# Scores in blocks of four banks instead of units of three, and three tiles of the first head group scored from moved float32r halves

**Profiler page.** One profiled execution on the slowest core, in us unless ns is written; L12 is line 12 of the kernel. 1 busy time (PEld: TensorE's weight loads), 2 busy tenths in 40 slices (PEclk: granted clock), 3 DMA queues, 4 the chain that ended last, 5 costly groups with the idle time before them and its releaser, 6 DMA issues.

```text
span 85.3 us, 1891 instructions; the slowest of 8 cores (84.6 to 85.3 us)
## 1 busy us (share of the span) xinstructions
PE 75.8 (89%) x782; PEld 35.5 (42%) x782; DVE 39.7 (47%) x116; ACT 68.7 (81%) x67; POOL 19.8 (23%) x40
## 2 busy tenths in 40 slices
PE   2977768599999999999989799999999999999960
PEld 1324312223233343232443355554555556567950
DVE  4888999999910000031030269510315606629650
ACT  1968608999999999999998899999998997901620
POOL 5567030082899991000000000000000000000030
PEclk9999999999999999999999999999999999999999
DMA  0948200288896975000000000000000000000004
GB/s 2 210 70 163 76 0 12 27 96 171 137 146 151 141 179 79 0 0 0 4 8 0 0 0 0 8 0 0 0 8 0 0 0 0 8 0 0 0 0 123
DMA packets 3803, 3.87 MB, mean 45 GB/s; under 512 B 1472, under 2 KB 2896, under 8 KB 3792
## 3 DMA queue, kind: packets, MB, share of 16 engines
q1 hardware_dynamic: 3360, 3.39, 21.7%
q10 hardware_dynamic: 432, 0.33, 1.9%
HBM read 1.09 MB, written 0.26 MB: 16 GB/s over the span
## 4 chain that ended last, share of the span: by engine, by line
PE 73%; ACT 7%; DVE 7%; DMA 5%; issue 3%; POOL 2%; SPq 0%; DVEq 0%; ACTq 0%
PE psum L622 34%; PE psum L603 14%; PE psum L544 9%; ACT E L480 7%; PE psum L674 5%; DMA X<-in_x 5%; PE psum L677 3%; POOL rstd L414 2%; PE psum L638 2%; PE psum L663 1%; DVE o_sb L994 1%; PE psum L652 1%; PE psum L670 1%; DVE XT L880 1%; DVE XN L820 1%
## 5 line engine op out<-in xcount | busy, mean ns | idle before, releaser
L480 ACT ACTIVATE E<-psum 128x1536 f32<-128x1536 f32 (+3 forms) x49 | 57.4, 1269 | 2.1 <-PE psum L603 1.7
L622 PE MATMUL psum<-E,V 128*32 128x256 f32 (+1 forms) x440 | 34.0, 421 | 0.6 <-DVE o_sb L994 0.5
L622 PEld LDWEIGHTS psum<-E,V 128*32 128x32 f32 x440 | 11.2, 109 | 14.1 <-issue 6.1
L603 PE MATMUL psum<-QT,KT 32*128 32x256 f32 (+1 forms) x160 | 15.7, 360 | 0.1
L603 PEld LDWEIGHTS psum<-QT,KT 32*128 32x128 f32 x160 | 8.4, 182 | 14.6 <-ACT E L480 8.4
L450 POOL TENSOR_TENSOR y<-projected,X 128x256 f32<-128x256 f32 x1 | 0.7, 721 | 49.3 <-ACT projected L492 49.3
L544 PE MATMUL psum<-Q_with_shift,K 32*128 32x512 f32 x56 | 8.0, 640 | 1.5 <-ACT E L480 1.2
L503 PE MATMUL psum<-warm 128*128 128x512 bf16 x17 | 5.9, 493 | 1.5 <-DVE warm L790 1.5
L1022 DVE COPY uT<-psum 16x512 f32<-16x512 f32 x1 | 0.7, 679 | 13.9 <-PE psum L646 13.9
L480 ACT ACTIVATE E<-psum,shift_all 128x512 f32<-128x512 f32 (+1 forms) x2 | 2.1, 1112 | 3.2 <-PE psum L709 3.2
L544 PEld LDWEIGHTS psum<-Q_with_shift,K 32*128 32x128 f32 x56 | 2.2, 182 | 5.4 <-ACT E L480 4.9
(11 more groups left out here) (113 smaller groups left out, 77.9 us busy)
## 6 DMA issues: line engine op xcount, KB each, us to landing
KT<-KS SPq DMA_DIRECT2D x6, 256.0 KB, 4.8
QT<-QS SPq DMA_DIRECT2D x6, 128.0 KB, 4.9
X<-in_x SPq DMA_DIRECT2D x2, 128.0 KB, 3.4
X<-in_x ACTq DMA_DIRECT2D x2, 128.0 KB, 3.6
w_fc<-in_L_ffn_w_fc SPq DMA_DIRECT2D x1, 256.0 KB, 4.2
w_proj<-in_L_ffn_w_proj SPq DMA_DIRECT2D x1, 256.0 KB, 4.6
out<-y SPq DMA_DIRECT2D x1, 128.0 KB, 1.8
out<-y SPq DMA_DIRECT2D x1, 64.0 KB, 1.7
```

The costliest lines, as they stand in the source:

```text
L480: nc.scalar.activation(E[:, at:at + banks, columns], scores[:, :, columns], ACT.Exp, bias=shift_all[:, 0:1] if n < UNSHIFTED else 0.0).the ...
L603: last = nc.tensor.matmul(bank(bank_of(s))[:, width * i:width * (i + 1)], KT[rows, g - 1, P * jt:P * (jt + 1)], QT[rows, g - 1, P * q[0]:P ...
L622: last = nc.tensor.matmul(o_bank[VW * h:VW * (h + 1), columns], V[:, jt, HG * g + h, :], E[:, at, width * i + of_unit.start:width * i + of ...
```

**Starting point.**

| | us |
|---|---|
| median of 3 runs (lowest to highest) | 87.04 (86.84 to 87.11) |
| profiled execution | 86.97 |
| its span, slowest of 8 cores | 85.3 |
| TensorE matmul busy | 75.8 (89%) |
| ScalarE busy | 68.7 (81%) |
| exponentials (L480), busy | 57.4 |
| values matmuls (L622), busy | 34.0 |
| scores of the later groups (L603), busy | 15.7 |

**Reference program.**

```python
def _L0_attn_ref(inputs, rotation_params, entangle_params):   # 16 heads of 8 channels
    x = inputs.reshape(B, T, 16, 8).transpose(0, 2, 1, 3)
    q = x * rotation_params[None, :, None, :]
    k = x * entangle_params[None, :, None, :]
    scores = jnp.einsum('bhid,bhjd->bhij', q, k) / np.sqrt(8)
    out = jnp.einsum('bhij,bhjd->bhid', jax.nn.softmax(scores, axis=-1), x)
    return out.transpose(0, 2, 1, 3).reshape(B, T, 128)

def _L0_ffn_ref(x, fast_b, w_fc, w_proj, u, v, gate):          # ternary weights, hidden 512
    h = _bitlinear(x, w_fc) + gate * (x @ v.T @ fast_b.T @ u.T)
    r = jnp.maximum(h, 0.0)
    return _bitlinear(r * r, w_proj)

x = x + _L0_attn_ref(_layernorm(x), ...)     # x: (4, 1024, 128)
x = x + _L0_ffn_ref(_layernorm(x), ...)
```

**Change tried.** Units of three banks become whole blocks of four. A block is scored by four matmuls side by side for each of its tiles, and its exponential is two instructions of two banks (block 0: one bank and three; the last block: four instructions of two banks and half of the columns). The blocks after block 0 go round a ring of six banks, and block b + 1 is scored once the first two banks of block b are done. Tiles 5 to 7 of the first group are scored from float32r halves, which six more DMAs, ahead of the others, move into `KT0` and a further place of `QT`. Values of blocks 0 to 2 are cut in halves, values of later blocks come one block after their exponential, and the other work stands behind other blocks; the hidden layer's two halves become four chunks.

```diff
-UNIT_BANKS = 3
-BUFFERS = 2
+ROUNDED_FROM = 5
-FIRST_RING, FIRST_AT, RING = 7, 6, UNIT_BANKS * BUFFERS
-E_BANKS = 21
+FIRST_RING, FIRST_AT, RING = 7, 6, 6
+E_BANKS = 20
...
+def block_banks(b):
+    if b == 0:
+        return first_banks(TILES)
+    return [(HG * (b - 1) + h) % RING for h in range(HG)]
...
-EXPS += [(bank_of(unit[0]), UNIT_BANKS, slot_of(unit[0]), columns, TILES + u + 1) for u, unit in enumerate(UNITS)
-         for columns in ([slice(0, HALF)] if u < LAST_UNIT else [slice(0, QW), slice(QW, HALF)])]
+EXPS += [(block_banks(b)[h], 2, block_slots(b)[h], columns, TILES + b + 1) for b in range(1, len(BLOCKS))
+         for columns in ([slice(0, HALF)] if b < LAST_BLOCK else [slice(0, QW), slice(QW, HALF)]) for h in (0, 2)]
+def exps_of_blocks(b):
+    return FIRST_EXPS[TILES] + (0 if b == 0 else len(first_runs(TILES)) + 2 * (b - 1))
...
-OUT_AT = [12, 23]
+OUT_AT = [10, 17]
 LOW_RANK_AT = [4, 6, 8, 9]
+PIECES_OF_BLOCKS = 3
-PIECES = [(0, None)] + [(jt, half) for jt in range(1, TILES) for half in range(QN)]
+PIECES = [(0, 0, None)] + [(0, jt, half) for jt in range(1, TILES) for half in range(QN)]
+PIECES += [(1, b, half) for b in range(PIECES_OF_BLOCKS) for half in range(QN)]
 BEHIND_TILE = [0, 1, 1, 2, 1, 2, 2]
-BEHIND_FIRST_UNIT, BEHIND_RING = 1, 2
-BEHIND_UNIT = {0: 2, 2: 1}
-W_AT = [16, 20]
-FFN_T_AT = 25
-FFN_H_AT = [27, 29]
+BEHIND_BLOCK = [2, 2, 2, 3, 3]
+W_AT = [13, 15]
+FFN_T_AT = 18
+FFN_H_AT = [19, 20, 21, 22]
...
+            def move_first(rows, places):
+                for i, n in ((0, 1), (1, 2), (3, 1)):
+                    c = D * HEADS[0][i]
+                    sp.dma_start(rows[QUAD_ROWS * i:QUAD_ROWS * (i + n), :].bitcast(F32), places[c:c + n * D, :, :].bitcast(F32)).then_inc(s_moved[0], 16)
             sp.wait_ge(s_ks, 1)
+            move_first(KT0, KS[:, :, P * ROUNDED_FROM:T])
+            sp.wait_ge(s_qs, 1)
+            move_first(QT[:, 0, :], QS)
             move(KT, KS, range(0, GP))
-            sp.wait_ge(s_qs, 1)
             move(QT, QS, range(0, GP))
...
+            def score_rounded(jt):
+                for h in range(HG):
+                    rows, at = slice(QUAD_ROWS * h, QUAD_ROWS * (h + 1)), P * (jt - ROUNDED_FROM)
+                    last = nc.tensor.matmul(bank(first_banks(jt)[h]), KT0[rows, at:at + P], QT[rows, 0, :],
+                                            start=True, stop=True, tile_position=(QUAD_ROWS * h, 0))
+                return last
...
+            def score(b):
+                G, tiles = BLOCKS[b]
+                g, q = OUTPUTS[G]
+                width = width_of(G)
+                if tiles[0] == 0:
+                    pe.wait_ge(s_moved[g], 16 * 2 * GP)
+                for i, jt in enumerate(tiles):
+                    for h in range(HG):
+                        rows = slice(QUAD_ROWS * h, QUAD_ROWS * (h + 1))
+                        last = nc.tensor.matmul(bank(block_banks(b)[h])[:, width * i:width * (i + 1)],
+                                                KT[rows, g - 1, P * jt:P * (jt + 1)], QT[rows, g, P * q[0]:P * q[0] + width],
                                                 start=True, stop=True, tile_position=(QUAD_ROWS * h, 0))
                 last.then_inc(s_S, 1)
...
-                score_quad(jt + 1, Q0S).then_inc(s_S, 1)
+                if jt + 1 == ROUNDED_FROM:
+                    pe.wait_ge(s_moved[0], MOVES_OF_FIRST)
+                (score_quad(jt + 1, Q0S) if jt + 1 < ROUNDED_FROM else score_rounded(jt + 1)).then_inc(s_S, 1)
                 first_values(BEHIND_TILE[jt])
...
+            for b in range(len(BLOCKS)):
+                pe.wait_ge(s_E, exps_of_blocks(b) + 1)
+                if b < LAST_BLOCK:
+                    score(b + 1)
+                if b + 1 < len(BEHIND_BLOCK):
+                    first_values(BEHIND_BLOCK[b + 1])
+                other_work(b)
+                if b > PIECES_OF_BLOCKS:
+                    G, tiles = BLOCKS[b - 1]
+                    pe.wait_ge(s_E, exps_of_blocks(b))
+                    for jt in tiles:
                         pv(G, jt)
+            G, tiles = BLOCKS[LAST_BLOCK]
+            for i, jt in enumerate(tiles):
+                pe.wait_ge(s_E, exps_of_blocks(LAST_BLOCK) + 2 * (i + 1))
+                pv(G, jt)
```

More of the change, by code:

```diff
@@ L49 @@
 VALUES = D + 1
+MOVES_OF_FIRST = 16 * 2 * 3
+ROUNDED_FROM = 5
 VALUES_AT = [VALUES * (g % 2) for g in range(GROUPS)]
@@ L109 @@
           for jt in range(0, TILES, OWN // width_of(G))]
[L110 to L125, removed]
@@ L128, with block_slots @@
-EXPS = [(first_banks(jt)[run[0]], len(run), first_slots(jt)[run[0]], slice(0, HALF), jt + 1) for jt in range(TILES) for run in first_runs(jt)]
+LAST_BLOCK = len(BLOCKS) - 1
+def block_banks(b):
+    if b == 0:
+        return first_banks(TILES)
+    return [(HG * (b - 1) + h) % RING for h in range(HG)]
+def block_slots(b):
+    return first_slots(TILES + b)
+EXPS = [(first_banks(jt)[run[0]], len(run), first_slots(jt)[run[0]], slice(0, HALF), jt + 1)
+        for jt in range(TILES + 1) for run in first_runs(jt)]
@@ L135 @@
+def exps_of_blocks(b):
+    return FIRST_EXPS[TILES] + (0 if b == 0 else len(first_runs(TILES)) + 2 * (b - 1))
 PLACES = {(0, jt, h): (first_slots(jt)[h], 0) for jt in range(TILES) for h in range(HG)}
-PLACES.update({(G, jt, h): (slot_of(HG * b + h), i) for b, (G, tiles) in enumerate(BLOCKS)
+PLACES.update({(G, jt, h): (block_slots(b)[h], i) for b, (G, tiles) in enumerate(BLOCKS)
                for i, jt in enumerate(tiles) for h in range(HG)})
 UNSHIFTED = len(first_runs(0))
-OUT_AT = [12, 23]
+OUT_AT = [10, 17]
@@ L195, in build @@
         QM = sb("QM", [P, OT, HG, D, PLACES_OF_CHANNEL])
+        KT0 = sb("KT0", [P, T - P * ROUNDED_FROM], F32R)
         KT = sb("KT", [P, GROUPS - 1, T], F32R)
-        QT = sb("QT", [P, GROUPS - 1, OWN], F32R)
+        QT = sb("QT", [P, GROUPS, OWN], F32R)
         E = sb("E", [P, E_BANKS, HALF])
@@ L278, in build @@
         s_ks, s_qs = sem("s_k_places"), sem("s_q_places")
-        s_moved = [sem(f"s_operands_moved{g}") for g in range(1, GROUPS)]
+        s_moved = [sem(f"s_operands_moved{g}") for g in range(GROUPS)]
         s_vz = sem("s_values_cleared")
@@ L369, in move @@
                     c, at = D * HEADS[1 + g][2 * i], 2 * QUAD_ROWS * i
-                    sp.dma_start(rows[at:at + 2 * QUAD_ROWS, g, :].bitcast(F32), places[c:c + 2 * D, :, :].bitcast(F32)).then_inc(s_moved[g], 16)
+                    rows_of_group = rows[at:at + 2 * QUAD_ROWS, g + rows.shape[1] - (GROUPS - 1), :]
+                    sp.dma_start(rows_of_group.bitcast(F32), places[c:c + 2 * D, :, :].bitcast(F32)).then_inc(s_moved[g + 1], 16)
+            def move_first(rows, places):
+                for i, n in ((0, 1), (1, 2), (3, 1)):
+                    c = D * HEADS[0][i]
+                    sp.dma_start(rows[QUAD_ROWS * i:QUAD_ROWS * (i + n), :].bitcast(F32), places[c:c + n * D, :, :].bitcast(F32)).then_inc(s_moved[0], 16)
             sp.wait_ge(s_preset, 1)
             sp.wait_ge(s_ks, 1)
+            move_first(KT0, KS[:, :, P * ROUNDED_FROM:T])
+            sp.wait_ge(s_qs, 1)
+            move_first(QT[:, 0, :], QS)
             move(KT, KS, range(0, GP))
-            sp.wait_ge(s_qs, 1)
             move(QT, QS, range(0, GP))
@@ L568, in maxima @@
                 pe.wait_ge(s_xc[1], 1)
-                for moved in s_moved:
+                pe.wait_ge(s_moved[0], MOVES_OF_FIRST)
+                for moved in s_moved[1:]:
                     pe.wait_ge(moved, 16 * 2 * GP)
@@ L579, in maxima @@
                                     rows = slice(QUAD_ROWS * h, QUAD_ROWS * (h + 1))
-                                    q, k = QT[rows, g - 1, P * t:P * (t + 1)], KT[rows, g - 1, HALF * half:HALF * (half + 1)]
+                                    q, k = QT[rows, g, P * t:P * (t + 1)], KT[rows, g - 1, HALF * half:HALF * (half + 1)]
                                 made(nc.tensor.matmul(aux_ps, q, k, start=True, stop=True, tile_position=(rows.start, 0)))
-                    pe.wait_ge(m_max, g + 1)
+                    if g == 0:
+                        pe.wait_ge(m_max, 1)
+                        for t in range(OT):
+                            last = nc.tensor.transpose(aux_ps[:, P * t:P * (t + 1)], QM0[:, t, :], ident[:, :])
+                        made(last)
@@ L584, in maxima @@
+                    pe.wait_ge(m_max, g + 2)
                     for t in range(OT):
-                        rows = QM0[:, t, :] if g == 0 else QM[:, t, :, :, :].rearrange("p h d s -> p (h d s)")
-                        last = nc.tensor.transpose(aux_ps[:, P * t:P * (t + 1)], rows, ident[:, :])
+                        last = nc.tensor.transpose(aux_ps[:, P * t:P * (t + 1)], QM[:, t, :, :, :].rearrange("p h d s -> p (h d s)"), ident[:, :])
                     made(last)
[L589 to L604, removed]
@@ L631, in first_values @@
                 for _ in range(count):
-                    jt, half = next(pieces)
```

(37 more changed lines are left out.)

**Outcome.** Change in run time: +1.9%.

The changed kernel takes 88.66 us (median of 4 runs, 88.31 to 89.11) against 87.08 us (86.84 to 87.24, 4 runs) of the kernel before, measured beside it: a ratio of 1.0188, 95% interval 1.0129 to 1.0246. The forecast was 85.6 us; it became slower. An execution in which one die ran over 1% longer than the other at a lower clock, or that took over 1.5% more than the kernel's fastest, is not compared; there are two, both of the kernel before with its output copied out three times.

The account below looks back on a forecast made before the run. The prediction took ScalarE's exponential stream, fed by TensorE's scores, as the bound, both nearly full. Late scores -2.9, waits left +1.3, ScalarE +0.8, first group and end -0.6 sum to -1.4 us: 85.6 us, range 84.4 to 87.2.

Parts of the forecast that it names:

- ScalarE's cost with two banks an instruction: In the exponential stream: two-bank exponentials start 0.91 us apart, so ScalarE's part grows from 42.9 to 43.7 us, +0.8 us.
- TensorE's cost: 24 score rounds instead of 32 save 3.5 us; three first-group tiles at about 0.44 us, not 1.14, save 2.1 us.
- The waits that remain: In the exponential stream: of 2.9 us of late scores most go, and 1.3 us of waits are left.
- the prediction's own sum: Exponential stage: -2.9 us late scores, +1.3 us waits left, +0.8 us ScalarE, -0.2 us first group.
- The end: Behind the last exponential: TensorE trails it by 0.4 us less; the tail is unchanged.
- The rival that was named: In the stream two-bank exponentials cost 1.03 us and scores stay late: about 88.5 us; chance of slower 0.16.
- The late moves that it added: In the first group: moved operands come late for tile 5, adding to the slower case; no size given.

**Why the prediction was wrong.**

The main cause of the slowdown is TensorE's clock: it falls to half for some microseconds on one to three of the eight cores in each execution, behind a wait of 1.21 us in which TensorE idles, and the slowest core sets the time. The wait stands where TensorE needs PSUM bank 7 for the next output and VectorE hasn't copied the last output out of it yet. With five unread matmuls put into that wait, and the wait as long as before, 1 core of 80 showed a lowered clock instead of 8 of 32, and the kernel took 87.46 us instead of 88.66 us, level with the kernel before (1.002, 0.9995 to 1.0045). With the wait itself removed by a different order of VectorE's copies it took 86.08 us, 1.1% below the kernel before. Each set against the kernel before that was measured beside it, these are +1.58, +0.17 and -1.14 us. So of 2.7 us about 1.4 us are the clock and about 1.3 us the delay, which ScalarE sees as a gap of 1.04 us or more. The forecast was -1.4 us: without the wait 0.3 us of the miss is left.

The Trainium skill, "TensorE: Matmul & The Clock Gate", section "What's actually happening", says that a monitor sets TensorE's clock by how busy it has been recently, with two states of 1.2 and 2.4 GHz. The trace agrees on the two states and on where the lower one comes: a granted clock of 0.50 between 50 and 52 us, behind a stretch of 2 us with 0.82 us of work. Another core kept 1.00 with 0.79 us of work in such a stretch, so which cores it hits is not shown.

Point by point:

- **ScalarE's cost with two banks an instruction: right.** The forecast was 0.91 us from start to start, worked out from a one-bank and a three-bank spacing of 0.48 and 1.34 us; measured were eleven in 10.20 us, 0.91 us. A block of four banks costs 1.83 us instead of 1.79 us, about 0.9 us over 24 blocks, where 0.8 us was forecast. By the Trainium skill, "ScalarE: Activation LUTs", section "What ACT_TABLE_LOAD costs" (186 ns and 0.833 ns an element, less 93 ns of overlap), the spacings would be 0.95 and 1.37 us, an estimate from that page; the traces show a little less.
- **TensorE's cost: right.** A round of scores takes 0.44 us with four row groups as with three, and the float32r tiles 0.51 us instead of 1.14 us.
- **The waits that remain: wrong, and this is the step that failed.** The prediction left 1.3 us for late scores in general and gave no time to a wait for the copy out of bank 7. That wait grew: the list of places for the low-rank steps, 4, 6, 8 and 9, is untouched by the diff, but counts blocks now and counted units of three banks before. In the kernel before, VectorE's last low-rank copy stood at 44.31 us and the copy out of bank 7 at 46.76 us. In the changed kernel the last low-rank step comes at block 9, right in front of the first values of the next output; VectorE, in its order, copies the low-rank product first and the output behind it (46.86 and 47.28 us), and TensorE's idle wait grows from 0.47 to 1.21 us. Without that wait the stage from the start of the first exponential to the end of the last took 60.3 to 60.5 us on seven of eight cores, and the prediction's own sum for it is 61.4 - 2.9 + 1.3 + 0.8 - 0.2 = 60.4 us. With it the cores at full clock need 61.45 us at best, as much as before, and the core with the lowered clock 63.04 us. So the term put at 1.3 us came to about 2.4 us at best at full clock and to about 3.9 us on that core (1.3 us and what the stage took above 60.4 us).
- **The clock: not in the prediction at all.** It took the granted clock of 1.00 for given. A wait of 1.21 us in which TensorE has nothing else to do made that unsafe: it lowered the clock of 8 cores of 32, and the wait partly filled of 1 in 80.
- **The end: wrong by 0.5 us.** TensorE was to trail the last exponential by 0.4 us less. It trails by 1.25 us on core 3 (75.22 against 73.97 us) where it was 1.11 us. From the blocks with a chunk of the hidden layer on, TensorE needs 0.44 + 0.63 + 1.00 = 2.07 us a block against ScalarE's 1.83 us, so the last blocks are bound by it again.
- **The rival that was named: wrong cause.** It had the change slower through two-bank exponentials at their whole duration of 1.03 us. The spacing is 0.91 us. It named about 88.5 us, next to the 88.66 us measured, and that is luck twice: the cause is another, and its own terms, 22 x 0.24 us more against 2.9 us less, add up to +2.4 us, which is 89.4 us. The late moves that it added were real but small: TensorE waited 0.52 to 0.76 us for the moved queries on seven cores, ScalarE lost 0 to 0.6 us by such waits, and without the tiles and the moves the kernel took 88.92 us, no less than with them.

What stays open: where the two cores at 0.98 lost their clock in one of four executions without the wait (86.83 us), since only the profiled execution has a trace; why the clock falls on some cores and not on others with the same wait; and whether the thinner work around the wait shares in it. In the kernel before, with its wait lengthened by more copies of the output, 1.07 us lowered no clock on 48 cores and 1.67 us lowered 3 of 16; in the changed kernel 1.21 us lowered 8 of 32.

**What to carry to other kernels.**

When the unit of a loop changes, every list of places that counts in that unit moves, also those that the diff doesn't touch: lay the other engines' in-order work (here VectorE's two copies) against the new places before counting a gain. A short idle wait of TensorE is dearer than its length when the clock falls behind it, and on eight cores the slowest one is what is measured: read the clock of every core, and compare a stage core by core from its own start. Work taken off one engine is worth only what the next limit leaves: 2.1 us less TensorE work in three tiles moved the stage by at most 0.3 us.

**What the runs showed of the hardware.**

- TensorE's clock fell to 0.50 and came back within about 4 us on some cores and not on others that had run the same instructions with the same wait: 8 of 32 behind 1.21 us, and 1 of 80 when all but 0.52 us of the wait was filled with matmuls that nobody reads.
- The fall costs the core about 1.5 us of the stage: 63.22 against 61.72 us in the changed kernel without the float32r tiles, 64.09 against 62.62 us in the kernel before with its output copied out three times; in the changed kernel itself 63.04 against 61.45 to 61.99 us.
- Six DMAs more ahead of the others made TensorE wait 0.52 to 0.76 us for the queries of tile 5 on seven cores, and 0.46 to 0.77 us for the next group's on seven. Without these six no core waits for a DMA at either place.
